# Fewer weight magnitudes in the bank of turned x, left projection halves ahead of the right ones, and new orders

**Profiler page.** How to read it: one execution, slowest core, us unless ns; L and a number is a source line. 1 busy time by engine, 2 the same in 40 slices (tenths; PEclk the granted TensorE clock), 3 DMA queues, 4 the chain that set the end, 5 groups by cost and what they waited for, 6 DMA issues and landing times.

```text
span 235.2 us, 4025 instructions; the slowest of 8 cores (232.7 to 235.2 us)
## 1 busy us (share of the span) xinstructions
PE 193.8 (82%) x1344; PEld 151.7 (64%) x1344; DVE 179.9 (77%) x430; ACT 139.0 (59%) x247; POOL 121.5 (52%) x142
## 2 busy tenths in 40 slices
PE   0006779899997997899898799899899999999883
PEld 0004559799986995455573344454598789999773
DVE  4899996999988686658169846899689999688710
ACT  4044764668574338758737738999645465666521
POOL 2287846465747802535305633656752768475520
PEclk9999999999999999589999769999999999999999
DMA  5930000000000000000000000000000000000011
GB/s 159 254 133 1 0 0 0 4 0 0 0 4 1 0 3 0 0 0 4 0 3 0 0 3 1 0 3 0 3 1 0 4 0 22 3 22 22 33 37 45
DMA packets 4035, 4.51 MB, mean 19 GB/s; under 512 B 304, under 2 KB 3760, under 8 KB 4016
## 3 DMA queue, kind: packets, MB, share of 16 engines
q1 hardware_dynamic: 4016, 4.26, 6.1%
HBM read 3.21 MB, written 1.05 MB: 18 GB/s over the span
## 4 chain that ended last, share of the span: by engine, by line
PE 49%; DVE 26%; ACT 8%; issue 6%; POOL 5%; DMA 4%; SPq 1%; DVEq 0%; ACTq 0%
PE near L737 6%; PE duo L658 6%; PE duo L661 5%; PE duo L659 5%; PE turn L671 4%; PE near L693 4%; DMA w_src<-in_L_ffn_w_gate 4%; PE near L695 3%; PE near L694 3%; PE duo L723 3%; ACT prob L589 2%; PE turn L708 2%; DVE qB L912 2%; DVE w_src L777 2%; DVE twin L898 2%
## 5 line engine op out<-in xcount | busy, mean ns | idle before, releaser
L658 PE MATMUL duo<-gu_hi,xT_hi 128*128 128x352 f32 x128 | 43.4, 340 | 1.5 <-DVE hb L854 1.4
L589 ACT ACTIVATE prob<-duo 128x768 f32<-128x768 f32 (+1 forms) x48 | 40.5, 888 | 6.5 <-PE duo L723 6.3
L659 PE MATMUL duo<-gu_lo,xT_hi 128*128 128x352 f32 x128 | 41.8, 328 | 0.0
L451 POOL TENSOR_TENSOR hb<-hb,h_rs 128x704 f32<-128x704 f32 x16 | 22.2, 1390 | 26.1 <-DVE h_rs L872 26.0
L472 POOL TENSOR_SCALAR_AFFINE_SELECT prob<-prob 128x512 f32<-128x512 f32 x32 | 20.5, 656 | 29.1 <-ACT prob L589 29.1
L661 PE MATMUL duo<-gu_hi,xT_lo 128*128 128x352 f32 x128 | 31.5, 328 | 0.0
L737 PE MATMUL near<-prob,vext 128*32 128x512 f32 (+3 forms) x256 | 25.6, 497 | 2.3 <-POOL prob L472 1.6
L658 PEld LDWEIGHTS duo<-gu_hi,xT_hi 128*128 128x128 f32 x128 | 24.8, 193 | 3.5 <-issue 3.2
L693 PE MATMUL near<-dn_hi,hT_hi 128*128 128x256 f32 x80 | 23.5, 293 | 2.2 <-DVE xT_lo L848 1.1
L559 ACT ACTIVATE mags<-hb 128x352 f32<-128x352 f32 x32 | 15.1, 470 | 16.8 <-DVE hb L881 11.8
L659 PEld LDWEIGHTS duo<-gu_lo,xT_hi 128*128 128x128 f32 x128 | 24.7, 193 | 0.0
(11 more groups left out here) (113 smaller groups left out, 456.6 us busy)
## 6 DMA issues: line engine op xcount, KB each, us to landing
out<-x SPq DMA_DIRECT2D x8, 128.0 KB, 1.7
w_src<-in_L_ffn_w_down SPq DMA_DIRECT2D x2, 352.0 KB, 7.7
x<-in_L_attn_x SPq DMA_DIRECT2D x2, 256.0 KB, 5.5
x<-in_L_attn_x SPq DMA_DIRECT2D x1, 512.0 KB, 8.7
w_src<-in_L_ffn_w_gate SPq DMA_DIRECT2D x1, 384.0 KB, 5.3
w_src<-in_L_ffn_w_up SPq DMA_DIRECT2D x1, 384.0 KB, 6.8
w_src<-in_L_ffn_w_gate SPq DMA_DIRECT2D x1, 256.0 KB, 6.8
w_src<-in_L_ffn_w_up SPq DMA_DIRECT2D x1, 256.0 KB, 6.8
```

The costliest lines, as they stand in the source:

```text
L451: pool.tensor_tensor(h, h, per_block(h_rs[:, i % 2, :], HB), ALU.mult).then_inc(q["h_norm"], 1)
L589: act.activation(prob[k][:, 2 * hp:2 * hp + 2, :], duo[hp][:, :, 0:width], ACT.Exp, scale=float(HD) ** -0.5).then_inc(at["probs"], 1)
L658: pe.matmul(o, hi[:, k, :], gu_hi[:, k, col:col + HALF], start=(k == 0), stop=False)
L659: pe.matmul(o, hi[:, k, :], gu_lo[:, k, col:col + HALF], start=False, stop=False)
```

**Starting point.**

| what | value |
|---|---|
| median of three runs | 236.59 us |
| the profiled execution | 236.95 us |
| its span on the slowest core (core 6) | 235.2 us |
| spans of the eight cores | 232.7 to 235.2 us |
| busy: TensorE matmul, VectorE, ScalarE, GpSimd | 193.8, 179.9, 139.0, 121.5 us |
| the 40 slices of TensorE, tenths busy | 0006779899997997899898799899899999999883 |
| the 40 slices of VectorE, tenths busy | 4899996999988686658169846899689999688710 |

**Computes.**

```python
def fp4_linear(x, w):                 # blocks of 16 along the last dim
    xq = fp4_quant_dequant(x)         # scale = max|block| / 6, grid 0 .5 1 1.5 2 3 4 6
    wq = fp4_quant_dequant(w)
    return jnp.einsum('bsk,nk->bsn', xq, wq)

def ffn(x):                           # w_gate, w_up (704, 256), w_down (256, 704)
    h = silu(fp4_linear(x, w_gate)) * fp4_linear(x, w_up)
    return fp4_linear(h, w_down)

# x: (16, 512, 256) f32; attn: 16 heads of 16, causal, q = k = v = its input
x = x + 0.5 * ffn(layernorm(x))
x = x + attn(layernorm(x))
x = x + 0.5 * ffn(layernorm(x))
```

**Change tried.**

`near`, the PSUM bank that turned x, the FFN output and the attention output use, takes the magnitudes of weight halves 1 and 3 only; before it took those of 1, 3, 5 and 7. TensorE holds its first use of that bank until rounding number 4 in place of number 8. Halves 5 and 7 now take their turn in the bank `mags`, which every other magnitude uses. The four lists are written anew: `gate_up_left` of tiles 0, 1 and 2 stand ahead of `gate_up_right:0`, and `gate_up_left:0` stands ahead of `w_turn:4` to `w_turn:7`, the turning of pieces 2 and 3. The rest of the lists is shuffled over small distances. The instructions are the same but for the bank of two magnitudes.

```diff
 TENSOR_ORDER = """
-    w_turn:0 w_turn:1 w_sub:0 w_turn:2 w_turn:3 w_turn:4 w_turn:5 w_sub:1 turn_x:0 w_sub:2 w_sub:3 w_sub:4
-    w_sub:5 w_turn:6 turn_x:1 w_sub:6 w_turn:7 w_sub:7 gate_up_left:0 gate_up_right:0 gate_up_left:1 turn_x:2
-    w_turn:8 gate_up_right:1 w_turn:9 w_sub:8 turn_x:3 gate_up_left:2 w_sub:9 gate_up_right:2 w_turn:10
...
+    w_turn:0 w_turn:1 w_turn:2 w_sub:0 w_turn:3 turn_x:0 w_sub:1 w_sub:2 turn_x:1 w_sub:3 gate_up_left:0
+    w_turn:4 w_turn:5 turn_x:2 w_sub:4 gate_up_left:1 w_sub:5 turn_x:3 gate_up_left:2 w_turn:6 w_turn:7 w_sub:6
+    w_sub:7 gate_up_right:0 turn_x:4 w_turn:8 w_turn:9 gate_up_right:1 gate_up_left:3 w_sub:8 w_sub:9
...
 VECTOR_ORDER = """
...
-    w_grid_y:0 w_grid_y:1 w_den:2 w_grid_code:0 w_rs:2 w_grid_code:1 w_grid_y:2 w_top:3 w_grid_code:2 w_den:3
-    w_grid_y:3 x_rc:0 x_ns:0 w_grid_code:3 w_grid_y:4 w_top:4 w_rs:3 w_grid_code:4 w_grid_y:5 w_den:4
-    w_grid_code:5 x_grid_y:0 w_rs:4 x_grid_code:0 w_top:5 w_grid_y:6 w_grid_y:7 w_grid_code:6 w_grid_code:7
-    x_top:1 rstd:1 w_grid_y:8 x_den:1 w_den:5 x_rc:1 x_lo:0 w_grid_code:8 ln_stats:2 x_grid_y:1 x_lo:1
-    x_grid_code:1 x_ns:1 w_rs:5 x_top:2 mul_left:0 w_grid_y:9 w_grid_code:9 rstd:2 w_grid_y:10 x_den:2
...
+    w_grid_y:0 w_grid_y:1 w_grid_code:0 w_grid_code:1 w_top:3 w_den:2 x_rc:0 w_den:3 w_grid_y:2 w_grid_y:3
+    w_grid_code:2 w_grid_code:3 w_rs:2 x_grid_y:0 rstd:1 x_grid_code:0 x_ns:0 ln_stats:2 w_grid_y:4 x_top:1
+    w_grid_code:4 x_den:1 x_lo:0 w_rs:3 x_rc:1 w_grid_y:5 rstd:2 x_top:2 w_grid_code:5 x_den:2 x_rc:2 x_lo:1
+    x_grid_y:1 x_ns:1 x_grid_code:1 w_top:4 x_grid_y:2 x_grid_code:2 mul_left:0 w_grid_y:6 w_den:4 x_lo:2
+    w_grid_code:6 w_rs:4 w_grid_y:7 mul_left:1 w_grid_code:7 x_top:3 x_den:3 w_grid_y:8 x_ns:2 x_rc:3
...
         GATE_UP = range(4)
+        NEAR_MAGS = (1, 3)
...
         def near_mags(n):
-            return n % 2 == 1 and n // 2 in GATE_UP
+            return n in NEAR_MAGS
...
-            held = {"near": (wsem["code"], 2 * len(GATE_UP))}
+            held = {"near": (wsem["code"], NEAR_MAGS[-1] + 1)}
```

More of the change, by code:

```diff
@@ L34 @@
 TENSOR_ORDER = """
-    w_turn:0 w_turn:1 w_sub:0 w_turn:2 w_turn:3 w_turn:4 w_turn:5 w_sub:1 turn_x:0 w_sub:2 w_sub:3 w_sub:4
-    w_sub:5 w_turn:6 turn_x:1 w_sub:6 w_turn:7 w_sub:7 gate_up_left:0 gate_up_right:0 gate_up_left:1 turn_x:2
-    w_turn:8 gate_up_right:1 w_turn:9 w_sub:8 turn_x:3 gate_up_left:2 w_sub:9 gate_up_right:2 w_turn:10
-    w_turn:11 turn_x:4 gate_up_left:3 w_sub:10 w_sub:11 gate_up_right:3 turn_h:0 gate_up_left:4 turn_x:5 h_sub:0
-    gate_up_right:4 turn_h:1 down:0 h_sub:1 gate_up_left:5 turn_h:2 gate_up_right:5 h_sub:2 down:1 turn_h:3
@@ L40 @@
[L40 to L54, removed]
@@ L55 @@
-    down:14 h_sub:15 down:15
+    w_turn:0 w_turn:1 w_turn:2 w_sub:0 w_turn:3 turn_x:0 w_sub:1 w_sub:2 turn_x:1 w_sub:3 gate_up_left:0
+    w_turn:4 w_turn:5 turn_x:2 w_sub:4 gate_up_left:1 w_sub:5 turn_x:3 gate_up_left:2 w_turn:6 w_turn:7 w_sub:6
+    w_sub:7 gate_up_right:0 turn_x:4 w_turn:8 w_turn:9 gate_up_right:1 gate_up_left:3 w_sub:8 w_sub:9
+    gate_up_right:2 turn_x:5 w_turn:10 w_turn:11 gate_up_right:3 w_sub:10 w_sub:11 turn_x:6 gate_up_left:4
+    turn_h:0 gate_up_right:4 turn_x:7 h_sub:0 gate_up_left:5 turn_h:1 gate_up_right:5 down:0 h_sub:1
@@ new lines @@
+    gate_up_left:6 turn_h:2 down:1 h_sub:2 gate_up_right:6 turn_h:3 down:2 h_sub:3 turn_h:4 down:3 h_sub:4
+    gate_up_right:7 turn_h:5 h_sub:5 down:4 turn_q:0 gate_up_left:7 turn_q:1 score:0 down:5 score:1 turn_q:2
+    score:2 score:3 pv:0 score:4 turn_q:3 score:5 score:6 pv:1 score:7 score:8 turn_q:4 pv:2 pv:3 score:9
+    score:10 turn_o:0 score:11 pv:4 turn_h:6 pv:5 h_sub:6 pv:6 turn_h:7 pv:7 score:12 h_sub:7 down:6 turn_q:5
+    down:7 score:13 score:14 turn_q:6 score:15 pv:8 turn_o:1 turn_q:7 score:16 pv:9 score:17 score:18 score:19
@@ new lines @@
+    pv:10 score:20 pv:11 score:21 turn_q:8 score:22 score:23 pv:12 turn_o:2 turn_q:9 score:24 pv:13 pv:14 pv:15
+    score:25 score:26 turn_q:10 turn_o:3 score:27 pv:16 turn_q:11 score:28 score:29 pv:17 score:30 turn_q:12
+    score:31 pv:18 score:32 score:33 pv:19 turn_q:13 score:34 score:35 pv:20 turn_o:4 score:36 turn_q:14
+    score:37 pv:21 score:38 pv:22 pv:23 score:39 score:40 turn_q:15 turn_o:5 score:41 score:42 pv:24 pv:25
+    score:43 pv:26 pv:27 score:44 score:45 turn_o:6 turn_x:8 score:46 score:47 pv:28 pv:29 pv:30 pv:31 turn_o:7
@@ new lines @@
+    turn_x:9 gate_up_left:8 turn_x:10 gate_up_right:8 gate_up_left:9 turn_x:11 gate_up_right:9 gate_up_left:10
+    gate_up_right:10 gate_up_left:11 turn_h:8 gate_up_right:11 turn_x:12 h_sub:8 down:8 gate_up_left:12
+    turn_x:13 gate_up_right:12 turn_h:9 turn_x:14 gate_up_left:13 h_sub:9 gate_up_right:13 down:9 turn_h:10
+    gate_up_left:14 h_sub:10 turn_x:15 gate_up_right:14 turn_h:11 down:10 h_sub:11 gate_up_left:15 turn_h:12
+    gate_up_right:15 h_sub:12 down:11 turn_h:13 h_sub:13 down:12 turn_h:14 down:13 h_sub:14 turn_h:15 down:14
@@ L56 @@
+    h_sub:15 down:15
 """
@@ L88 @@
-    h_grid_y:28 mul_left:15 h_grid_code:28 h_top:15 h_den:15 add_y:11 h_rs:15 h_grid_y:29 h_grid_code:29
-    h_grid_y:30 h_grid_code:30 add_y:12 h_grid_y:31 h_grid_code:31 add_y:13 add_y:14 add_y:15
+    w_grid_y:0 w_grid_y:1 w_grid_code:0 w_grid_code:1 w_top:3 w_den:2 x_rc:0 w_den:3 w_grid_y:2 w_grid_y:3
+    w_grid_code:2 w_grid_code:3 w_rs:2 x_grid_y:0 rstd:1 x_grid_code:0 x_ns:0 ln_stats:2 w_grid_y:4 x_top:1
+    w_grid_code:4 x_den:1 x_lo:0 w_rs:3 x_rc:1 w_grid_y:5 rstd:2 x_top:2 w_grid_code:5 x_den:2 x_rc:2 x_lo:1
@@ new lines @@
+    x_grid_y:1 x_ns:1 x_grid_code:1 w_top:4 x_grid_y:2 x_grid_code:2 mul_left:0 w_grid_y:6 w_den:4 x_lo:2
+    w_grid_code:6 w_rs:4 w_grid_y:7 mul_left:1 w_grid_code:7 x_top:3 x_den:3 w_grid_y:8 x_ns:2 x_rc:3
+    w_grid_code:8 w_grid_y:9 w_grid_code:9 w_top:5 w_den:5 x_grid_y:3 x_lo:3 w_rs:5 x_grid_code:3 mul_right:0
+    mul_left:2 h_top:0 w_grid_y:10 w_grid_code:10 x_ns:3 h_den:0 h_rs:0 w_grid_y:11 mul_right:1 w_grid_code:11
+    h_top:1 h_grid_y:0 h_den:1 h_rs:1 x_lo:4 mul_left:3 mul_right:2 h_grid_code:0 x_lo:5 h_grid_y:1
@@ new lines @@
+    h_grid_code:1 h_top:2 h_grid_y:2 h_grid_code:2 mul_right:3 h_top:3 x_lo:6 h_den:2 mul_left:4 h_rs:2
+    h_grid_y:3 h_grid_code:3 h_grid_y:4 mul_right:4 h_grid_code:4 h_den:3 h_grid_y:5 x_lo:7 h_rs:3 h_top:4
+    h_grid_code:5 mul_left:5 add_y:0 h_grid_y:6 h_den:4 h_rs:4 h_grid_code:6 h_grid_y:7 h_grid_code:7 mul_left:6
+    mul_right:5 h_grid_y:8 add_y:1 h_top:5 h_grid_code:8 h_den:5 h_rs:5 h_grid_y:9 h_grid_code:9 h_grid_y:10
+    add_y:2 h_grid_code:10 mul_right:6 h_top:6 h_grid_y:11 h_grid_code:11 add_y:3 attn_stats:0 attn_rstd:0
@@ new lines @@
+    ln_apply:0 h_den:6 h_rs:6 mul_right:7 q_parts:0 mul_left:7 add_y:4 q_parts:1 h_grid_y:12 h_top:7 add_y:5
+    h_grid_code:12 h_den:7 q_parts:2 h_rs:7 h_grid_y:13 h_grid_code:13 q_parts:3 h_grid_y:14 h_grid_code:14
+    o_copy:0 q_parts:4 rsum:0 context:0 h_grid_y:15 h_grid_code:15 o_copy:1 add_y:6 q_parts:5 add_y:7
+    attn_stats:1 q_parts:6 rsum:1 context:1 attn_rstd:1 q_parts:7 ln_apply:1 o_copy:2 q_parts:8 rsum:2 context:2
+    q_parts:9 o_copy:3 q_parts:10 rsum:3 context:3 q_parts:11 ln_stats:3 q_parts:12 o_copy:4 q_parts:13 rstd:3
@@ new lines @@
+    rsum:4 x_top:4 context:4 x_den:4 x_rc:4 x_ns:4 q_parts:14 o_copy:5 x_top:5 x_den:5 q_parts:15 x_grid_y:4
+    rsum:5 x_grid_code:4 context:5 o_copy:6 x_rc:5 rsum:6 x_lo:8 context:6 x_grid_y:5 x_grid_code:5 o_copy:7
+    x_ns:5 rsum:7 context:7 x_lo:9 ln_stats:4 mul_left:8 x_lo:10 x_top:6 mul_right:8 h_top:8 h_den:8 h_rs:8
+    rstd:4 mul_left:9 x_top:7 x_den:6 x_lo:11 h_grid_y:16 x_den:7 mul_right:9 h_grid_code:16 x_rc:6 mul_left:10
+    h_grid_y:17 h_grid_code:17 x_rc:7 x_ns:6 h_top:9 x_grid_y:6 mul_right:10 x_grid_code:6 h_top:10 x_grid_y:7
@@ new lines @@
+    h_den:9 h_den:10 h_rs:9 x_lo:12 h_rs:10 x_grid_code:7 mul_left:11 mul_right:11 x_ns:7 h_grid_y:18
+    h_grid_code:18 add_y:8 h_grid_y:19 h_grid_code:19 h_grid_y:20 mul_left:12 x_lo:13 h_grid_code:20 h_top:11
+    h_den:11 h_grid_y:21 h_rs:11 x_lo:14 mul_right:12 h_grid_code:21 h_grid_y:22 h_top:12 h_grid_code:22
+    mul_left:13 h_den:12 h_rs:12 h_grid_y:23 h_grid_code:23 h_grid_y:24 add_y:9 mul_right:13 h_top:13 x_lo:15
+    h_den:13 h_grid_code:24 h_rs:13 h_grid_y:25 mul_left:14 h_grid_code:25 h_grid_y:26 h_grid_code:26
@@ L90 @@
+    mul_right:14 h_top:14 h_den:14 h_rs:14 h_grid_y:27 add_y:10 h_grid_code:27 mul_left:15 h_grid_y:28
+    mul_right:15 h_grid_code:28 h_top:15 h_den:15 h_rs:15 h_grid_y:29 h_grid_code:29 add_y:11 h_grid_y:30
+    h_grid_code:30 add_y:12 h_grid_y:31 h_grid_code:31 add_y:13 add_y:14 add_y:15
 """
 SCALAR_ORDER = """
-    center:0 center:1 w_mags:0 w_mags:1 center:2 w_mags:2 w_mags:3 w_mags:4 center:3 w_mags:5 w_hi:0 x_mags:0
-    w_hi:1 w_hi:2 w_mags:6 w_mags:7 w_hi:3 w_hi:4 w_lo:0 w_mags:8 w_lo:1 w_hi:5 w_lo:2 x_hi:0 w_lo:3 w_hi:6
@@ L94 @@
[L94 to L102, removed]
```

(45 more changed lines are left out.)

**Outcome.** Run time went up by 3.2%.

The changed kernel took 244.8 us (median of four runs, 243.29 to 247.47) where the kernel before took 236.75 us in the same comparison: a ratio of 1.032, 95% interval 1.027 to 1.037. It is slower by 8 us. The profiled execution took 244.63 us, with a span of 242.9 us on its slowest core, core 5. The two profiles are compared on core 6, which spans 235.2 us before and 241.4 us after.

The account below looks back on a forecast made before the run. The prediction took VectorE as full on both sides of the place and both engines as near full after it, so it counted the smaller gain, 2.2 us, not 3.9: 236.6 - 2.2 = 234.4 us, range 231.8 to 237.2.

Parts of the forecast that it names:

- two left projection halves ahead: First 60 us, TensorE: when the first right half starts, two left halves of 1.94 us each are done, 3.9 us.
- a hole of 2.19 us on VectorE: VectorE's wait for silu ahead of the first product; an earlier first projection fills it, counted as 2.2 us.
- will start near 37 to 39 us as before: Right half of tile 0, needing pieces 2 and 3 rounded behind x: start unchanged, near 37 to 39 us.
- Follow in time in which TensorE waits today: First left half starts at about 26 us; left halves of tiles 1 and 2 follow in TensorE's waiting time.
- Its work stays the same: VectorE, full from 20 to 30 and 40 to 50 us: its work was claimed unchanged.
- The slower outcome: Lost second bank, later rounding: first right half at 41 us or later, end about 238.5 us; chance of slower 0.16.
- Counting nothing for the later lists: Orders of attention and of the second FFN: claimed to change little, counted as nothing.

**Why the prediction was wrong.**

It forecast 234.4 us, range 231.8 to 237.2, from two gains: TensorE two left projection halves ahead, and a hole of 2.19 us on VectorE filled. Measured were 244.8 us.

- **The step that failed: the first right half "will start near 37 to 39 us as before", with two left halves already done.** The left halves were done, worth the 3.9 us counted for them, but the right half started at 49.4 us on core 6, 12.3 us late. Two chains held it. On TensorE it stood, with the turning of weight piece 3, behind three left halves. These share one `duo` tensor, which silu and product of the left half before must first empty: the first product came at 37.8 us, so the second left half started at 38.6 (behind the turning of piece 2 as well, for which TensorE had waited 1.9 and 0.9 us), and the second product at 42.7, so the third started at 43.4 and was through at 45.4. On VectorE the last rounding of piece 3 was listed behind that second product, so it started at 43.2 us and not at 26.7, and its scaled weights were there at 45.3. Turning and copies then took until 49.4. The kernel before takes left and right halves in turn and has both tensors in use.
- **The main cause of the outcome is this late first right half, from two sides, each shown alone from the kernel before.** With three left halves ahead and the weights' rounding unmoved the kernel took 242.9 us (ratio 1.027), and the first FFN output was added 7.7 us late on core 6, some of it a wait of 2.19 us of that list's own; with one left half ahead the add was 3.2 us late. With the rounding of piece 3 late and the halves in turn (and the bank changed) the kernel took 241.8 us (ratio 1.025) and the add came 4.5 us late, where the bank alone made it 1.2. In the changed kernel the add is 13.5 us late, but its list puts two more projection halves ahead of it; on equal work, the start of the tenth half, it is 9.6 us late. The two parts, 7.7 and 4.5 us, come to more than that: they overlap, as both hold the same right half (45.3 and 45.4 us above). That is also why bringing the rounding forward while the left halves stayed ahead gave nothing back (246.9 us, the right half at 51.0); there the quantizing of x came later besides.
- **"Follow in time in which TensorE waits today": right only for the first half.** It was put at about 26 us and started at 29.0 (33.6 before). The time gained was lost behind it: until the first add TensorE was idle for 29.4 us in all, 23.4 before, and busy for 47.9 us, 40.4 before. Of the 7.5 us more of work, about 3.8 are the two halves moved ahead (1.94 us each, an estimate), and the rest fits halves that ran at the slow pace: the second left half and the first right one took about 3.5 us each and not 1.94.
- **"Its work stays the same" for VectorE: the same instructions, but not the same time.** Up to the eighth add its busy time grew from 94.1 to 97.9 us. About 3.1 us of the 3.8 lie in the short operations on 2 to 16 columns that make the layer norm factors and the scales of x, among them the ones that met a GpSimd operation (the last section shows them).
- **The hole ahead of the first product, the 2.2 us that the forecast was made of, closed (2.19 to 0.36 us) and was worth nothing.** The product came at the same time (37.9 and 37.8 us). VectorE had other work in the hole, and the silu that the product needs did not come sooner: on ScalarE it stood behind magnitudes of x that waited 3.28 us for VectorE, and started at 37.3 us though the left half had ended near 32.8. VectorE's waits for silu grew from 3.1 to 6.8 us up to the eighth add.
- **The slower outcome was named, with part of the mechanism, and too small.** It said late rounding, a right half at 41 us or later, and 238.5 us: 2 us for a delay of some 4. The delay was 12.3 us. That the left halves ahead cost by themselves was not in it.
- **Counting nothing for the later lists was right**: from the eighth add to the end it is 113.5 us before and 113.3 after.

Why 13.5 us early are only 6.2 at the end of core 6: 7.0 us came back between the fourth and the eighth add. In the kernel before, 12.78 us of that stretch ran at a granted clock of 0.73; with one left half ahead alone the same work took 9.98 us at 1.00, so some 2.8 us are the clock's. In the changed kernel the whole stretch ran at 1.00. The remaining 4.2 us fit with the two projection halves that the changed list has already behind it at the first add (2 times 1.94 us). Had that stretch run at the same clock in both, core 6 would have ended about 9 us late, an estimate (6.2 and 2.8).

**What to carry to other kernels.**

Two halves that take turns on two PSUM tensors are a double buffer; running one side ahead turns it into a single buffer, and each step then waits for its consumers, with the other side's ready work standing behind it in the list. Before work is moved into an engine's idle time, ask for each moved item what empties its output buffer, and for each item moved back which lists stand behind it: on engines that run in written order a delay of one entry can delay all that follow, on every engine that waits for one of them. A mark compares two orders only as far as the same work stands ahead of it. A part of a reordering is priced by putting it alone into the old kernel; taking it alone out of the new one leaves an order fitted to it, and here it made the kernel slower still (246.9 us with the rounding brought forward, 248.7 with the halves put in turn besides, 244.8 as changed).
